# Scattering rotated q into its block diagonal: engine copies before, SP transfers after, in a windowed attention stack

**Trace summary.** One profiled execution on the slowest core, in us unless ns is written; L12 is line 12 of the kernel. 1 busy time (PEld: TensorE's weight loads), 2 busy tenths in 40 slices (PEclk: granted clock), 3 DMA queues, 4 the chain that ended last, 5 costly groups with the idle time before them and its releaser, 6 DMA issues.

```text
span 3179.2 us, 43692 instructions
## 1 busy us (share of the span) xinstructions
PE 2646.0 (83%) x14960; PEld 1966.0 (62%) x14960; DVE 2305.6 (73%) x3360; ACT 1602.8 (50%) x2621; POOL 1225.2 (39%) x952
## 2 busy tenths in 40 slices
PE   4278888888898788888788888888988888888897
PEld 1147776556677367776377765577764677772555
DVE  5768777567877477786487775678773777864898
ACT  3236555445555455555465554455554555545422
POOL 2015444234443244444254443344432444430243
PEclk7679999999999999999999999999999999999999
DMA  2000000010000010000100000100000100001000
GB/s 98 0 6 26 19 20 23 14 46 20 19 25 19 7 53 19 19 20 25 34 26 19 19 25 14 44 21 19 25 19 7 33 19 19 19 19 31 1 1 14
DMA packets 36496, 71.86 MB, mean 23 GB/s; under 512 B 6654, under 2 KB 21628, under 8 KB 35452
## 3 DMA queue, kind: packets, MB, share of 16 engines
q10 hardware_dynamic: 15360, 47.20, 5.1%
q1 hardware_dynamic: 20988, 22.81, 2.3%
HBM read 21.76 MB, written 1.05 MB: 7 GB/s over the span
## 4 chain that ended last, share of the span: by engine, by line
DVE 38%; PE 29%; issue 18%; ACT 10%; POOL 4%; DVEq 0%; POOLq 0%; DMA 0%; SPq 0%; ACTq 0%
DVE arena L1270 13%; PE bank L412 7%; DVE arena L1261 6%; DVE arena L1279 3%; DVE arena L1260 3%; POOL arena L1569 3%; PE bank L458 3%; DVE arena L1286 3%; PE bank L439 2%; PE bank L682 2%; ACT arena L821 2%; ACT arena L824 2%; PE bank L522 2%; DVE arena L1301 2%; ACT arena L854 1%
## 5 line engine op out<-in xcount | busy, mean ns | idle before, releaser
L412 PEld LDWEIGHTS bank<-arena 128*128 128x128 f32 x6144 | 719.0, 194 | 73.9 <-issue 61.6
L412 PE MATMUL bank<-arena 128*128 128x64 f32 x6144 | 721.5, 276 | 14.3 <-issue 5.3
L1568 POOL TENSOR_TENSOR arena<-arena 128x512 f32<-128x512 f32 x192 | 244.2, 1272 | 807.3 <-DVE arena L1270 807.3
L439 PEld LDWEIGHTS bank<-arena 128*128 128x128 f32 x3072 | 409.8, 211 | 221.1 <-issue 123.4
L439 PE MATMUL bank<-arena 128*128 128x128 f32 x3072 | 435.0, 299 | 121.7 <-ACT arena L854 89.1
L1270 DVE SCALAR_TENSOR_TENSOR arena<-bank,arena 128x512 f32<-128x512 f32 x768 | 522.7, 743 | 12.7
L1560 POOL TENSOR_TENSOR arena<-arena 128x512 f32<-128x512 f32 x192 | 281.1, 1465 | 346.3 <-ACT arena L817 345.7
L1573 POOL TENSOR_TENSOR arena<-arena 128x512 f32<-128x512 f32 x192 | 209.2, 1089 | 374.2 <-DVE arena L1296 374.2
L1279 DVE COPY arena<-arena 32x1024 f32<-32x1024 f32 x192 | 270.1, 1407 | 92.3 <-POOL arena L1569 90.4
L854 ACT ACTIVATE arena<-bank 64x512 f32<-64x512 f32 x384 | 227.6, 593 | 209.6 <-PE bank L425 207.2
L831 ACT ACTIVATE arena<-arena 32x1024 f32<-32x1024 f32 x192 | 209.1, 1089 | 209.9 <-POOL arena L1569 179.7
(11 more groups left out here) (262 smaller groups left out, 4446.2 us busy)
## 6 DMA issues: line engine op xcount, KB each, us to landing
arena<-arena ACTq DMA_DIRECT2D x96, 384.0 KB, 3.4
arena<-in_wqkv SPq DMA_DIRECT2D x6, 1536.0 KB, 8.2
arena<-arena ACTq DMA_DIRECT2D x96, 96.0 KB, 3.2
arena<-in_wo SPq DMA_DIRECT2D x6, 512.0 KB, 3.5
arena<-in_w SPq DMA_DIRECT2D x6, 341.0 KB
arena<-in_x SPq DMA_DIRECT2D x4, 256.0 KB, 4.9
arena<-in_rot SPq DMA_DIRECT2D x1, 1024.0 KB, 6.2
arena<-in_ew SPq DMA_DIRECT2D x1, 1024.0 KB, 8.7
```

The costliest lines, as they stand in the source:

```text
L412: pe.matmul(bank[5][:, at_:at_ + 64], qbd[:, g % 2, a, hf * UW + wl].rearrange("p h t -> p (h t)"), kb[:, g % 2, a, t0:t0 + 2 * WIN], star ...
L439: mm = pe.matmul(o[:, j // 2, :, j % 2, :], vb[:, g % 2, 1 - j % 2, 2 * hf + j // 2, 128 * pair:128 * pair + 128], pts[:, j, :, 64 * pair: ...
L1568: pool.tensor_tensor(dst[:, 0, :], t4[:, 0, :], t4[:, 1, :], ALU.subtract)
```

**Old kernel.**

- time, median of 3 runs (range): 3191.57 us (3181.05 to 3196.5)
- span of the profiled execution: 3179.2 us
- busy: TensorE matmul, weight load: 2646.0 us (83%), 1966.0 us (62%)
- busy: VectorE, ScalarE, GpSimd: 2305.6 (73%), 1602.8 (50%), 1225.2 (39%)
- chain that ended last, by engine: DVE 38%, PE 29%, issue 18%, ACT 10%, POOL 4%
- scatter on VectorE (heads 2, 3), idle time before it: 192 copies of 1407 ns, 270.1 us; 92.3 us
- scatter on ScalarE (heads 0, 1), idle time before it: 192 copies of 1089 ns, 209.1 us; 209.9 us
- value shifts on ScalarE's queue: 96 x 384 KB landing after 3.4 us, 96 x 96 KB after 3.2 us
- mean busy share of the 16 DMA engines: under a tenth through nearly the whole span

**Task.**

```python
q, k, v = split(shift_tokens(x) @ Wqkv)          # heads of 64
q = l2norm(q) * qs ; k = l2norm(k) * ks
q = q * cos * scale + rotate_half(q) * sin * scale
k = k * cos / scale + rotate_half(k) * sin / scale
# each window of 32 queries sees its own 32 keys and the 32 before them
sim  = einsum('bhwie,bhwje->bhwij', bq, [bk_prev, bk]) * 8.0, masked
attn = softmax(sim)
out  = einsum('bhwij,bhwje->bhwie', attn, [bv_prev, bv])
y    = out @ Wo
```

**Change tried.** VectorE's and ScalarE's `place` are gone. SP issues four transfers per group in their place, one for each head, 32 partitions x 1024 elements each, all counting up one semaphore `q_placed` that the scores and the next rotation of q wait for. The two value shifts move from ScalarE's queue to SP's, behind the four of the same group. SP's weight loads are put in order with them. The zeroing of both halves of `qbd` is done at once at the start.

```diff
 
         pe_s = group("mean_mm var_mm q_mm k_mm v_mm n2_mm s_mm t_mm pv_mm y_mm fg_mm fa_mm fy_mm")
-        act_s = group("ln_sq ln_log ln_rstd sq_act log_act rn_act v_out exp_act pt_out o1_out xs_hi_act xv_hi_act placed_act xf_act gelu_act")
-        dve_s = group("ln_xc ln_n ln_out placed_dve max_dve sub_dve sum_dve rec_dve tab_dve mul_dve o0_out resid_dve xv_lo_dve xf0_dve hh_dve fres_dve")
+        act_s = group("ln_sq ln_log ln_rstd sq_act log_act rn_act v_out exp_act pt_out o1_out xs_hi_act xv_hi_act xf_act gelu_act")
+        dve_s = group("ln_xc ln_n ln_out max_dve sub_dve sum_dve rec_dve tab_dve mul_dve o0_out resid_dve xv_lo_dve xf0_dve hh_dve fres_dve")
         pool_s = group("split_hi split sqadd rotadd norm_pool xs_lo_pool")
         s = {**pe_s, **act_s, **dve_s, **pool_s}
         wqkv_in, wo_in, ff_in = sem("wqkv_in"), sem("wo_in"), sem("ff_in")
         v_shifted = [sem("v_shifted_even"), sem("v_shifted_odd")]
+        q_placed = sem("q_placed")
+        Q_PLACE = GH * 16
 
         z = group("const_in x_in tm_in rot_in fin_in out_done zeroed padded x_turned x_copied "
...
             sp.dma_start(rot_s, rot).then_inc(z["rot_in"], 16)
 
-            with sp.Fori(0, DEPTH) as layer:
-
+            def load_qkv(layer):
                 sp.wait_ge(s["split"], after(layer))
...
 
+            def load_out(layer):
                 sp.wait_ge(s["y_mm"], after(layer * B))
...
 
+            def load_ff(layer):
                 sp.wait_ge(s["fres_dve"], after(layer * B))
...
+
+            def place_q(pi, g):
+
+                sp.wait_ge(s["rotadd"], after(pi * 2 + 2))
+                for h in range(GH):
+                    rows = slice(HALF * h, HALF * h + HALF)
+                    sp.dma_start(qbd[rows, g % 2, :, :, h, :],
+                                 qst[rows].rearrange("p a (w t) -> p a w t", w=NW)).then_inc(q_placed, 16)
+
+            def shift_values(pi, g):
+
+                sp.wait_ge(s["v_out"], after(pi * 2 + 2))
+                sp.dma_start(vb[WIN:128, g % 2, 1], vb[0:128 - WIN, g % 2, 0]).then_inc(v_shifted[g % 2], 16)
+                sp.dma_start(vb[0:WIN, g % 2, 1, 1:4, :], vb[128 - WIN:128, g % 2, 0, 0:3, :]).then_inc(v_shifted[g % 2], 16)
+
+            def attention_moves(n, ahead):
+                for g in range(GROUPS):
+                    pi = n * GROUPS + g
+                    if g + 1 < GROUPS or ahead:
+                        place_q(pi + 1, (g + 1) % GROUPS)
+                        shift_values(pi + 1, (g + 1) % GROUPS)
+
+            def layer_moves(layer, another):
+                with sp.Fori(0, B - 1) as b:
+                    attention_moves(layer * B + b, True)
+                attention_moves(layer * B + (B - 1), False)
+                if another:
+                    p1 = (layer + 1) * B * GROUPS
+                    load_out(layer + 1)
+                    place_q(p1, 0)
+                    load_ff(layer + 1)
+                    shift_values(p1, 0)
+
+            load_qkv(0)
+            load_out(0)
+            load_ff(0)
+            place_q(0, 0)
+            shift_values(0, 0)
+            with sp.Fori(0, DEPTH - 1) as layer:
+                load_qkv(layer + 1)
+                layer_moves(layer, True)
+            layer_moves(DEPTH - 1, False)
 
 
...
                     pe.wait_ge(s["log_act"], after(pi * 2 + 4))
                 if hf == 0:
-                    pe.wait_ge(s["placed_act"], after(pi + 1))
-                    pe.wait_ge(s["placed_dve"], after(pi + 1))
+                    pe.wait_ge(q_placed, (pi + 1) * Q_PLACE + 1)
                     pe.wait_ge(s["rotadd"], after(pi * 2 + 2))
                 for wl in range(UW):
...
                 act.activation(rnb[:, kind, :], lnb[:, kind, :], ACT.Exp, bias=consts[:, 3:4], scale=-0.5).then_inc(s["rn_act"], 1)
 
-            def place(pi, g):
-
-                act.wait_ge(s["rotadd"], after(pi * 2 + 2))
-                for h in range(2):
-                    rows = slice(HALF * h, HALF * h + HALF)
-                    ins = act.activation(qbd[rows, g % 2, :, :, h, :],
-                                         qst[rows].rearrange("p a (w t) -> p a w t", w=NW), ACT.Copy)
-                ins.then_inc(s["placed_act"], 1)
-
             def values_out(pi, g, c):
 
                 act.wait_ge(s["v_mm"], after(pi * 2 + c + 1))
                 act.activation(vb[:, g % 2, 0, 2 * c:2 * c + 2, :],
                                bank[4][:, :].rearrange("p (m d) -> p m d", m=2), ACT.Copy).then_inc(s["v_out"], 1)
-                if c == 1:
-                    act.wait_ge(s["v_out"], after(pi * 2 + 2))
-                    act.dma_start(vb[WIN:128, g % 2, 1], vb[0:128 - WIN, g % 2, 0]).then_inc(v_shifted[g % 2], 16)
-                    act.dma_start(vb[0:WIN, g % 2, 1, 1:4, :], vb[128 - WIN:128, g % 2, 0, 0:3, :]).then_inc(v_shifted[g % 2], 16)
 
             def exponent(n, u):
...
                             values_out(pi + 1, g1, 1)
                     else:
-                        if v_too:
-                            place(pi + 1, g1)
                         if qk_too:
                             squares(pi + 2, Q)
...
 
 
-            dve.memset(qbd[:, 0], 0.0)
+            dve.memset(qbd, 0.0)
             dve.memset(kb[:, :, :, 0:WIN], 0.0)
             dve.wait_ge(z["rot_in"], 16)
...
                                                    tab[:, t, :], ALU.mult, ALU.mult)
                 ins.then_inc(s["mul_dve"], 1)
-
-            def place(pi, g):
-
-                dve.wait_ge(s["rotadd"], after(pi * 2 + 2))
-                for h in range(2, GH):
-                    rows = slice(HALF * h, HALF * h + HALF)
-                    ins = dve.tensor_copy(qbd[rows, g % 2, :, :, h, :], qst[rows].rearrange("p a (w t) -> p a w t", w=NW))
-                ins.then_inc(s["placed_dve"], 1)
 
             def maximum(n, u):
...
                         sums(n, u)
                     else:
-                        if v_too:
-                            place(pi + 1, (g + 1) % GROUPS)
                         maximum(n, u)
                         sums(n, u)
...
                 rotation(0, kind)
             dve.memset(vb[0:WIN, :, 1, 0, :], 0.0)
-            place(0, 0)
-
-            dve.memset(qbd[:, 1], 0.0)
             dve.memset(pts, 0.0)
             tables(1, K)
...
                 pool.wait_ge(s["mul_dve"], after(pi * 2 + kind + 2))
                 if kind == Q:
-                    pool.wait_ge(s["placed_act"], after(pi))
-                    pool.wait_ge(s["placed_dve"], after(pi))
+                    pool.wait_ge(q_placed, pi * Q_PLACE + 1)
                 dst = qst if kind == Q else kb[:, g % 2, :, WIN:]
                 pool.tensor_tensor(dst[:, 0, :], t4[:, 0, :], t4[:, 1, :], ALU.subtract)
```

More of the change, by code:

```diff
@@ L913, in first_values @@
                 values_out(p0, 0, 1)
-                place(p0, 0)
                 squares(p0 + 1, K)
@@ L1385, in whole_layer @@
                     dve.memset(vb[0:WIN, :, 1, 0, :], 0.0)
-                    place(p1, 0)
                     tables(p1 + 1, K)
@@ L1545, in _ @@
                 pool.sem_inc(n, 1)
+            pool.sem_inc(q_placed, 1)
             def shifted_lo(n, b):
```

**Estimate beforehand.** No engine is full in attention; a loop through several holds groups to 21.9 us. Taking 1.5 us off about 90 of 96 groups gives 135 us, with the scatter's latency inside the slack: 3070 us, 8 times in 10 between 3020 and 3400.

**After the run.** The edit cost 2.1% of the run time.

The kernel after takes 3256.27 us (median of 4 runs, 3253.26 to 3264.58) against 3186.44 us for the kernel before, run beside it (3181.05 to 3196.5). The ratio is 1.0207 with a 95% interval of 1.0176 to 1.0238 (the two medians alone give 1.0219): it is slower by 2.1%.

A forecast was written before the change was run, and what follows sets the result against it.

The forecast's parts named there:

- The relief shortens about 90 groups by 1.5 us each, 135 us.: Attention stages: with the copies off VectorE and ScalarE, about 90 of 96 groups shorten by 1.5 us, 135 us.
- its first step: Attention groups: without its copies ScalarE starts to move the transposes out about 1.5 us earlier.
- The scores may come some 9 us after q is rotated, to keep the gain.: Between rotated q and scores: 8.85 us before the change, so some 9 us was allowed for the scores to begin.
- The slack: Between rotated q and scores: the some 9 us allowed, inside which a transfer latency of about 6.5 us was to fit.
- The prediction's own gain: Attention loop: about 1.5 us less per group, 135 us over about 90 groups.
- The latency is about 6.5 us.: Scatter of rotated q: 4.2 us for moving the pieces plus some 2 us from issue to landing, about 6.5 us.
- The price of a piece: Scatter of rotated q: 16.5 ns of engine time for each of 4096 pieces of 128 bytes per group.
- the sum: Scatter latency: 4096 x 16.5 / 16 = 4.2 us, plus some 2 us beside the data, about 6.5 us.
- the 2 us that the sum had for all that is not data: Scatter latency: some 2 us from issue to landing beside the data, as a small load lands in 1.7 us.
- At 45 ns per piece the time would be 3470 us.: Scatter, strongest way to a slower kernel: pieces cost 45 ns or more, latency about 14 us, time about 3470 us.
- The sum for a loss: Attention loop at 45 ns per piece: about 14 us latency, loop 25 us, 3 us more per group, about 3470 us.

**Why it became slower, and where the prediction failed.**

The forecast was 3070 us, faster than before; 3256 us were measured, slower by 2.1%.

**The main cause.** The scatter by transfers brings q to the scores 8.96 us after it is rotated, where TensorE is ready for it after 5.95 us. TensorE therefore stands still in the third of the four groups of every sequence, for 2.85 us on average, and after such a wait its granted clock is near the lower of its two levels (1.2 and 2.4 GHz, 0.50 and 1.00 of full): 0.61 over the 8.8 us after one of them, so that the scores take 6.27 us on average in that group instead of 3.68. TensorE was busy for 76.9 us longer with the same 14960 matmuls. With 408 useless matmuls put into these waits, and nothing else changed, the transfer came as late as before, the granted clock was 1.00 over the 8.8 us after such a wait, the scores took 3.87 us on average, and the time fell from 3256 to 3169 us, 0.8% below the kernel before. The fallen clock is thus what turned a gain into a loss.

**The balance.** On the base of the kernel before at 3192.43 us, which ran beside the experiments: with no scatter at all the kernel takes 3079 us, so the relief of VectorE and ScalarE is worth 113 us. The kernel after is at 1.0207, 3258 us, so the scatter by transfers costs 179 us. The matmuls put into the waits take back about 89 us of it. The other 90 us were not taken apart by a run of their own; most of them must be the latency itself, as with these matmuls the third group's scores still begin 3.02 us later after rotated q than with no scatter, about 72 us over the 24 sequences. Sum: -113 + 90 + 89 = +66.

**"The relief shortens about 90 groups by 1.5 us each, 135 us."** Nearly right in size, 113 us, and right in its first step: the move of the transposes starts 1.46 us earlier. Its spread was wrong. With the scatter left out, the way from the first to the second group stays at 16.90 us, as TensorE works there without waiting; from the second to the third it falls by 2.8 us, from the third to the fourth by 0.7, and to the next sequence by 1.7.

**"The scores may come some 9 us after q is rotated, to keep the gain."** This is the first step that failed. The 8.85 us were read from the kernel before, where the copies' delays and a dip of the clock (0.61 from 1716.20 to 1720.60 us) themselves held the scores back. With the scatter left out TensorE is ready after 5.95 us. The slack was measured in the schedule that the change does away with. The prediction's own gain should have shown it: scores that begin 9 us after rotated q shorten nothing, and a loop shorter by 1.5 us wants them after 7.35.

**"The latency is about 6.5 us."** It was 8.96 us, the second step that failed; at 6.5 us the wait would have been some 0.5 us. The price of a piece was not the reason: 16.5 ns was predicted, from loads with pieces of twice the size, and it was less. In 4.1 us of the kernel after, before the value shifts (1759.1 to 1763.2 us; the second line has packets, MB and share of the 16 engines), 1895 packets took 0.417 x 16 x 4.1 = 27.4 us, 14.4 ns each.

```profile
DMA packets 1895, 0.24 MB, mean 59 GB/s; under 512 B 1895, under 2 KB 1895, under 8 KB 1895
q1 hardware_dynamic: 1895, 0.24, 41.7%
```

```profile
q10 hardware_dynamic: 160, 0.49, 36.0%
```

The last fence is the kernel before over the 4.7 us in which it shifts the values of a group, also from SBUF to SBUF, in rows of 3 and 4 KB: 0.36 x 16 x 4.7 = 27.1 us for 0.49 MB. So an engine moves about 8.9 bytes per ns in pieces of 128 bytes and 18 in these rows. The Trainium skill, page "DMA: Bandwidth & Descriptors", section "Why small descriptors are slow (HBM only)", says that transfers from SBUF to SBUF don't suffer from small pieces, with a transfer between cores as its example; here, within one core, they do, and the measurement decides.

What the sum had wrong is that the 16 engines work in full from start to end. Over the first 6.1 us after rotated q they were busy for 0.58 of the time. Issuing the four transfers took SP 4.1 us, more than the 2 us that the sum had for all that is not data, and they landed one after the other, 3.5, 5.3, 7.0 and 8.9 us after rotated q. What keeps the engines from being full is not shown. The value shifts, put right behind on the same queue, add to the tail: with them issued by ScalarE, before q is rotated, the scores' data came about 1 us sooner and the kernel took 3209 us. With half of the pieces the last transfer landed after 4.6 us, the scores began without a wait after 5.95 us, and the kernel took 3071 us.

**"At 45 ns per piece the time would be 3470 us."** This was the way to a slower kernel that the prediction named. The direction came true, by another trigger: the kernel is slower already at 14.4 ns per piece, because the engines were not full, because the slack was smaller and because of the clock. The sum for a loss had microseconds of latency alone; no term of it was the speed of TensorE after a wait, and that is worth about 89 us.

**The clock.** The Trainium skill, page "TensorE: Matmul & The Clock Gate", section "HAM oscillation — how this bites in real kernels", describes a kernel in which every wait for a transfer throttles TensorE, so that the next work starts at the lower clock. The trace agrees, though not for every wait: in the kernel after, 35 of the 96 groups had first scores of over 4.8 us, in the kernel before 6. With the value shifts issued by ScalarE, a wait of 1.94 us was followed once by scores of 3.79 us and once by 7.05. In the last sequence of a layer the fourth group also waits, 3.05 us on average against none before, and the way from it over the feed-forward to the next layer's first scores is 102.6 to 110.0 us instead of 100.1 to 102.9. Over the five layer changes this makes 29.8 us of the 83.5. With the useless matmuls it was 99.7 to 105.3 us, and 7.3 of the 29.8 us were left; how much of them the changed order of SP's transfers makes is not shown.

**What to carry to other kernels.**

Read a slack from the schedule as it will be, not as it is: the engine that is relieved may be the one that made the slack, and leaving the new operation out is the run that measures both the gain and the room it leaves. Price a new wait in front of matmuls twice, by its length and by the slower clock after it, and put other matmuls into it where any can be had. Count a scatter by transfers in pieces, with its issue time, and keep large transfers from following at once on the same queue. Don't take the engines for full when you sum it up: here they were busy for 0.58 of the time.

**What was not expected of the hardware.**

- Useless work made the kernel faster: 408 matmuls of 0.23 us, 11 in the wait of 2.8 us of each third group and 6 in each fourth, took 87 us off the whole, and 2.5 us off the way from the third to the fourth group.
- The clock dips in the kernel before too, in the same place of the loop, without any transfer: TensorE was busy for 1.75 of 4.20 us, and the next 4.4 us were granted 0.61. Taking the engine copies away removed this dip as well (with no scatter, the head outputs took 1.95 us where the trace of before has 3.32), which gave 1.74 of the 2.9 us by which the scores could begin sooner. Over the whole run the 16 matmuls of the head outputs took over 2.3 us in 34 of 192 cases before and in 10 with no scatter.
- The issue of a transfer by SP has no fixed price, and it is not set by the transfer's own pieces. In the kernel after, four transfers of 1024 pieces each follow one another, and the two value shifts follow them. The first and the last of the four, and the second shift:

```profile
1759.08 0.63 SPq L287 DMA_DIRECT2D arena<-arena  x1
...
1761.65 1.54 SPq L287 DMA_DIRECT2D arena<-arena  x1
...
1764.48 1.96 SPq L294 DMA_DIRECT2D arena<-arena  x1
```

With half of the pieces each of the four took 0.64 us on average, and the second shift, the same transfer as above, took:

```profile
1658.12 0.59 SPq L294 DMA_DIRECT2D arena<-arena  x1
```

So issuing became slower behind many pieces issued just before; from how many on is not shown.
